# A selective-scan kernel: softplus finished on VectorE with w and ln(w) in PSUM, and a fifth state buffer

### What is the reference?

```python
proj = x @ x_proj_w.T + x_proj_b
dt_r, Bm, C = jnp.split(proj, [64, 80], axis=-1)
dt = jax.nn.softplus(dt_r @ dt_proj_w.T + dt_proj_b)
A = -jnp.exp(A_log)
dA = jnp.exp(einsum('bld,dn->bldn', dt, A))
dBX = (dt * x)[..., None] * Bm[:, :, None, :]
# prefix scan over l:  h[l] = dA[l] * h[l-1] + dBX[l]
y = einsum('bldn,bln->bld', h, C)
x = layernorm(x + y)
w = ternary_quantize(ffn_weight) * alpha
x = layernorm(x + (x @ w.T + ffn_bias))
```

### What does the change do?

ScalarE writes w = 1 + e over z in PSUM (misc), instead of into an SBUF tile w_z, which goes. VectorE computes there what GpSimd did: (w - 1) - (max(z, 0) + e), and after ScalarE has written ln(w) over w, dt = ln(w) minus that. The pass v = w - 1 on ScalarE and two of GpSimd's three passes per half are gone; VectorE has three passes per half instead of one. The state buffers are five instead of four. On the DMA queue both parts of u are written before the first is read back and before the result is stored, and x transposed is loaded in slot 0 instead of slot 9. Preparation steps of TensorE and ScalarE stand one slot later, and TensorE's transposes of B wait for dt, since they overwrite the same PSUM bank.

```diff
--- before.py
+++ after.py
@@ -46,6 +46,7 @@
 PLACES = 4
 ADD_PLACE = 2
 LAG = 3
+STATES = 5
 
 
 
@@ -121,7 +122,6 @@
         xt = [sb(f"xt{k}", [P, H, LC]) for k in range(2)]
         proj = sb("proj", [PROJ, LC])
         e_z = sb("e_z", [P, H, LC])
-        w_z = sb("w_z", [P, H, LC])
         dtt = [sb(f"dtt{k}", [P, H, LC]) for k in range(2)]
         a_first = [sb(f"a_first{k}", [P, H, N, NLS]) for k in range(2)]
         u_parts = [sb(f"u_parts{q}", [P, QT, PARTS, D], BF16) for q in range(2)]
@@ -131,12 +131,12 @@
         b_diag = [sb(f"b_diag{k}", [P, NBL, BL, N], BF16) for k in range(2)]
         c_all = sb("c_all", [P, NG, NLS, G, LS])
         decay = [sb(f"decay{g}", [P, NLS, G, LS]) for g in range(STREAMS)]
-        states = [sb(f"states{k}", [P, G, LS]) for k in range(4)]
+        states = [sb(f"states{k}", [P, G, LS]) for k in range(STATES)]
         past = sb("past", [P, 2, G])
         carry = sb("carry", [P, STREAMS, G])
 
         xs = [sb(f"xs{k}", [P, LT, D]) for k in range(2)]
-        xnt = w_z[:, 1].rearrange("p (h l) -> p h l", h=H)
+        xnt = e_z[:, 1].rearrange("p (h l) -> p h l", h=H)
         stats = sb("stats", [P, LT, 6])
         mean_var = sb("mean_var", [P, LT, 2])
         mean_scaled = sb("mean_scaled", [P, LT])
@@ -151,7 +151,7 @@
         names = """w_in bias_in bias_ok bias_set const_ok minus_ok zero_ok pad_ok abs_ok sum_ok tern_ok alog_ok aneg_ok
             xs_in c_out b_out b_in stored
             proj_ps b_ps brest_ps z_ps ut_ps urest_ps xnt_ps ffn_ps
-            proj_ok abs_z exp_z w_ok t_ok v_ok ln_ok q_ok dt_ok u_ok b1_ok b2_ok b3_ok
+            proj_ok abs_z exp_z w_ok t_ok ln_ok q_ok dt_ok u_ok b1_ok b2_ok b3_ok
             aarg_ok afirst_ok decay_ok scan_ok past_ok first_ok carry_ok dbx_ok prod_ok y_ok y_sum0 y_sum1
             stats_ok mv_ok scaled_ok lnv_ok rstd_ok shift_ok xn_ok xnt_ok s2_ok""".split()
         S = {n: sem(n) for n in names}
@@ -227,6 +227,8 @@
 
             def slot(i, s):
                 nxt, prev = i + 1, i - 1
+                if s == 0 and exists(i + 2):
+                    load_xt(i + 2)
                 if s == 1 and exists(nxt):
                     c_save(nxt)
                 if s == 2 and exists(i):
@@ -242,14 +244,12 @@
                     c_load(i, 1, 3, "prod_ok", unit(prev, UPC + 3) + 1 if exists(prev) else None)
                 if s == 8 and exists(nxt):
                     c_load(nxt, 0, 0, "prod_ok", unit(i, 5) + 1)
+                if s == 9 and exists(nxt):
+                    u_save(nxt, 0)
+                    u_save(nxt, 1)
+                    u_load(nxt, 0)
                 if s == 9 and exists(i - 2):
                     store(i - 2)
-                if s == 9 and exists(nxt):
-                    if exists(i + 2):
-                        load_xt(i + 2)
-                    u_save(nxt, 0)
-                    u_load(nxt, 0)
-                    u_save(nxt, 1)
                 if s == 11 and exists(nxt):
                     c_load(nxt, 0, 1, "prod_ok", unit(i, 9) + 1)
                     c_load(nxt, 0, 2, "prod_ok", None)
@@ -310,21 +310,6 @@
             nc.gpsimd.affine_select(out=ident[:], in_=ident[:], compare_op=ALU.not_equal, fill=1.0, base=0,
                                     pattern=[[-1, P]], channel_multiplier=1).then_inc(S["const_ok"], 1)
 
-            def minus_err(c, h):
-
-                n = 2 * c + h
-                pool.wait_ge(S["v_ok"], n + 1)
-                pool.wait_ge(S["t_ok"], n + 1)
-                d = dtt[c % 2][:, h, :]
-                nc.gpsimd.tensor_tensor(d, d, e_z[:, h, :], ALU.subtract).then_inc(S["q_ok"], 1)
-
-            def dt_of(c, h):
-                n = 2 * c + h
-                pool.wait_ge(S["ln_ok"], n + 1)
-                pool.wait_ge(S["q_ok"], n + 1)
-                d = dtt[c % 2][:, h, :]
-                nc.gpsimd.tensor_tensor(d, d, w_z[:, h, :], ALU.add).then_inc(S["dt_ok"], 1)
-
             def u_of(c, h):
                 n = 2 * c + h
                 pool.wait_ge(S["dt_ok"], n + 1)
@@ -342,12 +327,8 @@
                 last.then_inc(S["aarg_ok"], 1)
 
             def prep(c, k):
-                if k in (1, 4):
-                    minus_err(c, k // 4)
-                if k in (2, 5):
-                    dt_of(c, k // 5)
-                if k in (3, 6):
-                    u_of(c, k // 6)
+                if k in (4, 6):
+                    u_of(c, (k - 4) // 2)
                 if k == 7:
                     first_decays(c)
 
@@ -370,7 +351,7 @@
                     pool.wait_ge(S["carry_ok"], carried(c - 1, g))
                     end = carry[:, g, :]
                 else:
-                    end = states[unit(i, s) % 4][:, :, LS - 1]
+                    end = states[unit(i, s) % STATES][:, :, LS - 1]
                     if c == 0:
                         pool.wait_ge(S["afirst_ok"], 1)
                 nc.gpsimd.tensor_tensor(past[:, unit(i, s + 2) % 2, :], a_first[c % 2][:, h, ng * G:(ng + 1) * G, ls],
@@ -394,7 +375,7 @@
                 pool.wait_ge(S["scan_ok"], n + 1)
                 if at(i, s + 2) is not None and not begins(i, s + 2):
                     take_past(i, s)
-                hs = states[n % 4]
+                hs = states[n % STATES]
                 if ls == NLS - 1 and (c + 1) % CPB:
                     nc.gpsimd.tensor_copy(carry[:, g, :], hs[:, :, LS - 1]).then_inc(S["carry_ok"], 1)
                     pool.wait_ge(S["carry_ok"], carried(c, g))
@@ -428,24 +409,21 @@
                 n = 2 * c + h
                 act.wait_ge(S["z_ps"], n + 1)
                 if c:
-                    act.wait_ge(S["q_ok"], n - 1)
+                    act.wait_ge(S["w_ok"], n - 1)
+                if h and c >= 3:
+                    act.wait_ge(S["ffn_ps"], 2 * (c - 3) + 2)
                 nc.scalar.activation(e_z[:, h, :], misc[h][:], ACT.Abs).then_inc(S["abs_z"], 1)
                 act.wait_ge(S["abs_z"], n + 1)
                 nc.scalar.activation(e_z[:, h, :], e_z[:, h, :], ACT.Exp, scale=-1.0).then_inc(S["exp_z"], 1)
-                if c:
-                    act.wait_ge(S["dt_ok"], n - 1)
-                if h and c >= 3:
-                    act.wait_ge(S["ffn_ps"], 2 * (c - 3) + 2)
-                act.wait_ge(S["exp_z"], n + 1)
-                nc.scalar.activation(w_z[:, h, :], e_z[:, h, :], ACT.Identity, bias=1.0).then_inc(S["w_ok"], 1)
-
-            def log_z(c, h):
-
-                n = 2 * c + h
-                act.wait_ge(S["w_ok"], n + 1)
-                act.wait_ge(S["t_ok"], n + 1)
-                nc.scalar.activation(e_z[:, h, :], w_z[:, h, :], ACT.Identity, bias=-1.0).then_inc(S["v_ok"], 1)
-                nc.scalar.activation(w_z[:, h, :], w_z[:, h, :], ACT.Ln).then_inc(S["ln_ok"], 1)
+
+            def w_of(c, h):
+
+                act.wait_ge(S["t_ok"], 2 * c + h + 1)
+                nc.scalar.activation(misc[h][:], e_z[:, h, :], ACT.Identity, bias=1.0).then_inc(S["w_ok"], 1)
+
+            def ln_of(c, h):
+                act.wait_ge(S["q_ok"], 2 * c + h + 1)
+                nc.scalar.activation(misc[h][:], misc[h][:], ACT.Ln).then_inc(S["ln_ok"], 1)
 
             def u_part(c, q, j, ready, count, done):
 
@@ -477,16 +455,17 @@
                     nc.scalar.activation(proj[:], misc[0][0:PROJ, :], ACT.Identity, bias=proj_bias[:]).then_inc(S["proj_ok"], 1)
                 if k == 0:
                     exp_z(c, 0)
-                if k == 1:
-                    log_z(c, 0)
+                if k in (1, 3):
+                    w_of(c, k // 3)
+                if k in (2, 4):
+                    ln_of(c, k // 4)
                 if k == 2:
                     exp_z(c, 1)
-                if k == 3:
+                if k == 4:
                     b_part(c, 0, "b_ps", c + 1, "b1_ok")
-                    log_z(c, 1)
-                if k == 4:
+                if k == 5:
                     b_part(c, 1, "brest_ps", 2 * c + 1, "b2_ok")
-                if k == 5:
+                if k == 6:
                     b_part(c, 2, "brest_ps", 2 * c + 2, "b3_ok")
                 if k == 8:
                     for q in range(2):
@@ -523,7 +502,7 @@
                 if q:
                     act.wait_ge(S["ffn_ps"], 2 * c + q)
                 else:
-                    act.wait_ge(S["dt_ok"], 2 * min(c + 3, NCH))
+                    act.wait_ge(S["w_ok"], 2 * min(c + 3, NCH))
                 nc.scalar.activation(xnt, misc[q][:].rearrange("p (h l) -> p h l", h=H), ACT.Copy).then_inc(S["xnt_ok"], 1)
 
             def post(c, k):
@@ -591,10 +570,10 @@
                     dve.wait_ge(S["dbx_ok"], n + 1)
                 else:
                     dve.wait_ge(S["first_ok"], taken(i, s))
-                if n >= 4:
-                    dve.wait_ge(S["y_ok"], n - 3)
+                if n >= STATES:
+                    dve.wait_ge(S["y_ok"], n - STATES + 1)
                 nc.vector.tensor_tensor_scan(
-                    out=states[n % 4][:].rearrange("p g l -> p (g l)"),
```

(38 more changed lines are left out.)

### What did one profiled run look like?

How to read it: one execution, slowest core, us unless ns; L and a number is a source line. 1 busy time by engine, 2 the same in 40 slices (tenths; PEclk the granted TensorE clock), 3 DMA queues, 4 the chain that set the end, 5 groups by cost and what they waited for, 6 DMA issues and landing times. The chain is left out here.

```text
span 950.8 us, 19707 instructions
## 1 busy us (share of the span) xinstructions
PE 729.8 (77%) x7170; PEld 606.7 (64%) x7170; DVE 730.1 (77%) x886; ACT 594.0 (62%) x1141; POOL 805.0 (85%) x808
## 2 busy tenths in 40 slices
PE   3267778796888778698777969888697877969784
PEld 1156666675667666586656757776676666758673
DVE  5057788888788787888868888787788877878982
ACT  4554666666676664777646677766657775666523
POOL 2169998989979898999969999898988979899981
PEclk8669999999998999999988999999897998989996
DMA  2676749393865939486492946749394674939301
GB/s 64 127 168 131 222 110 245 88 215 89 207 167 134 240 81 186 123 212 162 120 229 55 228 132 176 198 122 251 56 201 134 153 222 121 244 59 238 137 1 44
DMA packets 157060, 144.86 MB, mean 152 GB/s; under 512 B 85987, under 2 KB 128293, under 8 KB 156965
## 3 DMA queue, kind: packets, MB, share of 16 engines
q1 hardware_dynamic: 156964, 143.62, 61.4%
HBM read 119.98 MB, written 23.59 MB: 151 GB/s over the span
## 5 line engine op out<-in xcount | busy, mean ns | idle before, releaser
L596 DVE TENSOR_TENSOR_SCAN states<-decay,dbx 128x1024 f32<-128x1024 f32 x256 | 584.0, 2283 | 102.4 <-PE y L754 48.1
L404 POOL TENSOR_TENSOR states<-states,c_all 128x1024 f32<-128x1024 f32 x256 | 603.8, 2359 | 22.2 <-DVE states L596 2.5
L739 PE MATMUL dbx<-b_diag,u_stack 128*128 128x64 bf16 x4096 | 291.2, 255 | 124.5 <-DVE states L596 82.6
L739 PEld LDWEIGHTS dbx<-b_diag,u_stack 128*128 128x128 bf16 x4096 | 256.3, 127 | 182.1 <-DVE states L596 102.7
L422 ACT ACTIVATE decay<-dtt,a_neg 128x508 f32<-128x508 f32 x512 | 333.7, 705 | 0.0
L754 PE MATMUL y<-ident,states 128*128 128x128 f32 x2048 | 291.0, 288 | 12.1 <-DVE xs L618 11.1
L754 PEld LDWEIGHTS y<-ident,states 128*128 128x128 f32 x2048 | 242.4, 151 | 13.8 <-issue 12.3
L518 ACT ACTIVATE xs<-xs,shift,rstd 128x256 f32<-128x256 f32 x128 | 69.5, 591 | 47.3 <-POOL shift L362 47.3
L376 POOL TENSOR_TENSOR past<-a_first,states 128x8 f32<-128x8 f32 x192 | 41.2, 214 | 56.9 <-DVE states L596 56.7
L458 ACT ACTIVATE u_parts<-misc 128x512 bf16<-128x512 f32 x96 | 52.1, 584 | 54.8 <-PE misc L817 54.7
L583 DVE TENSOR_TENSOR dbx<-dbx,past 128x8 f32<-128x8 f32 x240 | 39.1, 163 | 58.9 <-POOL past L376 31.4
(11 more groups left out here) (62 smaller groups left out, 482.6 us busy)
## 6 DMA issues: line engine op xcount, KB each, us to landing
c_all<-c_scr SPq DMA_DIRECT2D x128, 512.0 KB, 7.1
u_stack<-u_scr SPq DMA_DIRECT2D x256, 128.0 KB, 4.8
u_scr<-u_parts SPq DMA_DIRECT2D x32, 384.0 KB, 6.2
xt<-in_x_t SPq DMA_DIRECT2D x16, 512.0 KB, 7.6
xs<-in_x SPq DMA_DIRECT2D x16, 512.0 KB, 7.8
out_y<-xs SPq DMA_DIRECT2D x16, 512.0 KB, 6.7
b_diag<-b_scr SPq DMA_DIRECT2D x256, 8.0 KB
b_scr<-b_parts SPq DMA_DIRECT2D x64, 32.0 KB, 1.9
```

The lines of the kernel that those rows point to most:

```text
L404: nc.gpsimd.tensor_tensor(hs[:], hs[:], c_all[:, g // H, ls], ALU.mult).then_inc(S["prod_ok"], 1)
L596: nc.vector.tensor_tensor_scan(out=states[n % 4][:].rearrange("p g l -> p (g l)"), data0=decay[g][:, ls].rearrange("p g l -> p (g l)"), da ...
L739: last = nc.tensor.matmul(dbx[n % 2][:, b, :, k::LS // BL].rearrange("p g l -> p l g"), u_stack[c % 2][:, blk, h * P:(h + 1) * P], b_diag[ ...
```

### What were the times without the change?

| | |
|---|---|
| device time, median of 2 runs | 954.1 us (947.29 to 960.92) |
| profiled execution: its time / its span | 952.61 us / 950.8 us |
| GpSimd busy | 805.0 us (85%) |
| VectorE busy | 730.1 us (77%) |
| TensorE matmul busy | 729.8 us (77%) |
| ScalarE busy | 594.0 us (62%) |
| mean granted TensorE clock | 0.922 of full speed |
| DMA | 144.86 MB, hardware queue 61.4% of the 16 engines |

### What did the forecast say?

It took GpSimd before and VectorE after to bound slots 1 to 6: 3 us less in each of 15 chunks, 45 us, less a quarter for late handovers, so 954 - 34 = 920 us, range 896 to 944.

### Did it help?

The kernel now needs 2.9% more time.

The changed kernel took 974.67 us (median of 11 runs, 967.6 to 981.24) against 953.74 us of the kernel before (median of 10): ratio 1.0293, interval 1.0237 to 1.035. The ratio is taken over fast runs alone, in which the kernel before took about 947 us; the medians of all runs give 974.67 / 953.74 = 1.022. The change made the kernel slower by 2.9%, where I had forecast 3.6% faster.

The account below looks back on a forecast made before the run.

Parts of the forecast that it names:

- GpSimd loses 81 us, VectorE gains 44 us and becomes the fuller engine: Whole kernel: GpSimd loses 81.4 us, to 724 us; VectorE gains 44 us, to 774 us, and becomes the fuller engine.
- Handovers of w and ln(w) between VectorE and ScalarE will sometimes be late: Where dt is made: some of four ordered handovers per half come late; a quarter comes off the 45 us gain.
- My strongest rival: In-order VectorE waits behind ScalarE's decays, delaying scans 2 us for each of 32 halves: 975 us; slower: chance 0.05.
- A fifth state buffer removes the scan's wait for TensorE's sum: At the scan: a fifth state buffer removes most of its 48.1 us of waiting for TensorE's sum.
- Slots 1 to 6 shrink from 26 us, bounded by GpSimd, to 22 or 23, bounded by VectorE: 3 us less a chunk: Slots 1 to 6: GpSimd's about 26 us becomes VectorE's 22 to 23 us, 3 us less in each of 15 chunks.
- The 2.5 us of waiting in that sum: Slots 1 to 6 before the change: GpSimd's waiting for ScalarE's e_z, 2.5 us of its about 26 us per chunk.
- The early loads and the reordered stores lie off the path: On the DMA queue: the early loads and reordered stores lie off the path; no size was given.
- my sum: Slots 1 to 6 of a chunk: GpSimd's units, passes and waiting before; VectorE's units, sums and dt after; 3 us less.

### Why was the prediction wrong?

**The main cause.** A chunk cannot begin before its u (x times dt) has been written to DRAM and read back into u_stack, and in the changed kernel that is what ends every chunk. The last load of the first half of u lands within 0.1 us of the start of TensorE's first dbx in all 15 later chunks. It did so already in 12 of them in the kernel before, so this chain was the limit there before anything was changed, and what the slots just ahead of the boundary became shorter could only be waited away. u lands 24.9 us after the start of scan 8 of the chunk ahead (its scans count from 0 to 15), as before (24.8 us), while the scans had become fast enough to start scan 15 at 20.3 us instead of 22.2. TensorE waited 59 us for u after the first chunk, before 25. The proof is a rearranged queue. Two loads of C stood just ahead of u's write; with one of them issued before B's loads, the other behind u's read, and no other change, u landed at 21.4 us and the changed kernel took 927.1 us, ratio 0.966 to the kernel before, instead of 1.029. In the kernel before with only the order of the DMA queue changed as in the diff ("the new queue" below) TensorE waits 5 us for u after the first chunk, and there the same move gained next to nothing (940.0 us, without it 943.2).

**Why u is late.** Softplus in PSUM occupies the bank that the transposes of B use, so these wait for dt and stand one slot later. B's 16 small loads are issued from one queue, in 9.8 us, and they and the two loads of C behind them moved 4 us, to just ahead of u's write; the read of u could then be issued only 6.4 us after its write, where the same queue with the old compute needs 2.8 us. Putting only the late B into the kernel before with the new queue cost 0.8% by the times (950.4 against 943.2 us), 1.4% by the ratios, and delayed u's landing by 2.5 us. So the new queue, which alone brings u 3.8 us earlier (21.0 instead of 24.8 us), was spent on the late B, and the 3.0 us that slots 1 to 14 became shorter were waited away.

**Where the 19.4 us of longer span lie.** The 13 middle chunks are 0.4 us longer each, 5 us in all. The first two chunks grew by 6.6 us; with the two loads of C moved the first took 45.2 us instead of 50.5 (before 47.1) and the second 52.5 instead of 55.2 (before 52.0), so that growth goes with u's wait too. The first scan's 4.5 us and the last chunk's 3.0 us do not: with u on time they were still 2.7 and 3.6 us. No run settles what these are; the last chunk took 79.7 to 82.8 us in every run but that of the kernel before (76.9).

**Point by point.**

- *GpSimd loses 81 us, VectorE gains 44 us and becomes the fuller engine.* Right for GpSimd: it lost 78 us, busy 727.0 us. VectorE's two new groups are 43.5 us, as computed, but its busy total grew by only 32 us, to 762.0 us: instructions that follow each other on VectorE overlap in the records (a dtt pass from 409.29 to 409.97 us, the scan behind it from 409.89), and the page counts such time once. Each instruction counted for itself, the sum grew by 42.8 us.
- *Handovers of w and ln(w) between VectorE and ScalarE will sometimes be late.* They cost VectorE 4 us in all. My strongest rival, scans that stand behind VectorE's waits for w and ln(w), had the price of 975 us; the number came true by luck, with another mechanism.
- *A fifth state buffer removes the scan's wait for TensorE's sum.* That wait, 48.1 us, no longer appears for the scan. It was not tried alone.
- *Slots 1 to 6 shrink from 26 us, bounded by GpSimd, to 22 or 23, bounded by VectorE: 3 us less a chunk.* The size was right for slots 1 to 14 (45.5 to 42.5 us), by luck, since the place was not: slots 1 to 6 took 19.5 us and then 19.3; slots 1 to 4 became 1.3 us longer and slots 5 to 9 3.7 us shorter. I had added all of GpSimd's work in slots 1 to 6 as if the scans kept step with it. GpSimd fell behind instead: its product started 0.9 us after the end of its scan in slot 1, 4.5 us in slots 6 and 7, and 1.1 us again in slot 10. The 2.5 us of waiting in that sum were too much as well, since 17.6 of the 40.0 us are one wait before the first scan.
- *The early loads and the reordered stores lie off the path.* This is the step that failed. The queue decides when u lands, and u's landing ends the chunk: the new queue alone, in the kernel before, gained 1.7% (943.2 us), and the changed compute with the old queue took 1021.6 us. The kernel before already showed TensorE waiting 40.2 us for u_stack, 25 of them after the first chunk; my sum had only the work of GpSimd or VectorE in each slot and put this wait at nothing, and it became 59 us.
- *Left out: what the wait does to TensorE.* At the change of chunk near 442 us the granted clock fell to 0.60 in the 4 us around the first dbx. From the first to the second dbx of a chunk it took 6.8 us on average, against 5.6 us before; at the boundaries where the clock stayed at full it took 5.2 us in both. That is most of the 1.3 us by which slot 0 grew. The Trainium skill, "TensorE: Matmul & The Clock Gate", section "What's actually happening", says that the throttled clock is the default state and that activity releases it; this boundary agrees, with 0.60 after TensorE had been busy for 1.70 of 4 us and 0.97 again in the next 4 us.
- *Left out: the preparation of the first chunk.* Its B comes late too: b_diag's first load was issued at 30.6 us instead of 27.3, and the first scan began 4.5 us later, not quite a quarter of the whole loss. The late B alone, in the kernel before with the new queue, moved the load by 0.8 us and the first scan by 0.7 us (52.9 to 53.6), so most of the 4.5 us has another cause, which no run shows.

```profile
L208 SPq DMA_DIRECT2D b_diag<-b_scr x256: 567/567/1645, 30.6 to 868.6; - x128
```

This row is of B's loads in the kernel after: ns of one issue (least, median, most), first and last issue in us. 16 issues of at least 567 ns are the 9.8 us that the queue is not free for anything else.

Transfers ahead in the queue delay the later ones even when nothing waits for them by a semaphore: with the changed kernel's read of u freed of its wait for the write (it read the u of chunk 0 each time), it was issued 5.3 us earlier and yet landed only 1.1 us earlier. The Trainium skill, "DMA: Bandwidth & Descriptors", section "Queues, rings and completion order", says that each DMA engine takes the descriptors of a ring in the order in which they stand there; this run fits it.

What stays open, besides the two ends of the kernel: how much of the 3 us per chunk comes from the fifth buffer and how much from the passes taken off GpSimd.

### What carries over to other kernels?

Where a chunk's operand makes a round trip through DRAM, follow that chain from its producer to its first consumer and compare its length with the slots beside it; taking work off the fullest engine shortens only the slots, and what they win beyond the chain's slack is waited away. When a bank of PSUM is kept longer, look at what else used it and what its results queue up in front of: here B's 16 small loads pushed 1 MB of C in front of u. And an issue order is part of the change: the same compute was 6.7% slower than the kernel before, 2.9% slower, or 3.4% faster by where a few transfers stood in the queue.

### What I had not expected of the hardware

One queue's issuing is a resource of its own. In the kernel after, 16 loads of 8 KB move 128 KB in all and take 9.8 us to issue, and meanwhile the DMA engines are busy for 0.14 to 0.29 of the time; the two loads of 512 KB behind them are issued in 0.95 us and then fill the engines: in the kernel before with the new queue, where these loads are issued at 455.8 us, the share is 0.64 from 456 to 458 us, 1.00 in the next 2 us and 0.23 in the 2 us after. What comes next pays: in the changed kernel u's write is issued right behind the loads of C, and it takes 6.4 instead of 2.8 us until u can be read back.
